# First row pair split into single rows from the second MLP product to x2, and the FFN's first expert into two one-row items

## Chip, cores and metric

One core of one Trainium2 chip runs the whole kernel in one launch. The metric is the device time of that core in microseconds (us), the median of repeated executions. A profiled execution gives the span (first to last instruction) and the trace.

## What is computed

One decoder layer on x (4 rows of 256 tokens by 128 features), with post-layernorms. Its three parts:

```
x = _layernorm(x + _L0_attn_ref(x, ...))              # HGRN block with ternary weights, then a gated MLP
x = _layernorm(x + _L0_xattn_ref(x, ctx, ctx, ...))   # one-head cross-attention over ctx, padded by length
x = _layernorm(x + _L0_ffn_ref(x, W1, b1, W2, b2, Wr, br))
# _L0_attn_ref
o = bitlinear(rmsnorm(hgrn_scan(i, f)) * swish(g), w_o)
residual = o + residual
z = bitlinear(swish(gate) * y, w_down)                # gate, y = split(bitlinear(h, w_gate)); inner width 352
return residual + z
# _L0_xattn_ref
attn = softmax(where(mask, NEG, Q K^T * scale)); return (attn V) W^T + b
# _L0_ffn_ref: 8 experts of hidden width 512, the best 2 of 8 weigh in, but all 8 are computed
h = gelu(xf W1[e] + b1[e]); out = sum_e weights[:, e] * (h W2[e] + b2[e])
```

bitlinear normalises each token, rounds it to 8 bits by its peak and multiplies by weights rounded to -1, 0, 1. The result of the first layernorm is called x1 below, that of the second x2.

## The kernel before

The 1024 tokens are 8 tiles of 128 tokens (partitions) by 128 features; a row has two tiles. Everything up to x2 works on **units**: unit 0 is rows 0 and 1 (tiles 0 to 3, the first pair), unit 1 rows 2 and 3 (tiles 4 to 7, the second pair). The FFN works on **items**, one for each pair and expert: items 0 to 7 are the first pair with experts 0 to 7, items 8 to 15 the second pair.

The order on each engine is written out by hand, in the table `ORDER` with a string for PE (TensorE), ACT (ScalarE), DVE (VectorE) and Pool (GpSimd). A word is a stage and its numbers: `x1:0` is stage x1 of unit 0, `fc1:n:c` the first product of item n for hidden chunk c (4 chunks of 128), `fc2:n:j` the second product of item n for its tile j, `gelu:n:c` the activation of a chunk, `high` and `low` its split into two fp16 parts, `combine:n` the gated addition into `acc`, `whigh:m:n` and `wlow:m:n` the split of the FFN's weights into fp16 parts, `warm:k` k matmuls on zeros into a bank nobody reads (L1552). Each engine executes its words in order, and semaphores hold a word until its inputs are there.

The late stages of a unit, in order: `down` (the MLP's second product, L1465, then on VectorE z + residual and the layernorm's statistics, L1171, L1027 to L1032, and on GpSimd the power -1/2, L598), `x1` (normalise, L1037; transpose, L1378; copy, L792), `scores` (L1479 and L1480; the row minimum, L1184), `softmax` (L797), `turn` (transposes of the probabilities, L1493; copy, L802), `attend` (L1503), `ln2` (L1195, statistics, power), `x2` (normalise, transpose; fp16 high part x2_hi, L806), `x2_lo` (low part, L1203), `x2_t` (fp32 copy for the router, L809). All of them take four tiles: two PSUM banks A and B of the unit hold a row each. `out_q`, `res`, `mlp_q`, `gate`, `z_q` are earlier stages, which the second pair passes while the first is in these.

A chunk of the FFN's first product is three matmuls of 512 columns (weights high times x2 high, low times high, high times low: L1566, L1567, L1571) into bank H[c % 2]. Its GELU is L827. The second product runs in fp32 for items 0 to 3 (L1595) and in three fp16 products per chunk from item 4 on (L1597 to L1599). ScalarE needs one table for exponentials and another for GELU; L842 loads the GELU table by an idle activation.

The order is thus one chain of stages for unit 0, with unit 1 some stages behind, then the FFN of unit 0 on TensorE with unit 1's remaining stages between its products, then the FFN of unit 1.

Of the kernel before, what the change touches and what calls it, by code (L numbers as in the profile page):

```python
# [38 lines left out]
TILE0 = tuple(row * TILES for row in ROW0)  # L39

# [42 lines left out]
SPLIT_FROM = 4  # L83


ITEMS = [(0, 4, e) for e in range(EXPERTS)] + [(4, 8, e) for e in range(EXPERTS)]
# [10 lines left out]

def first_use(n):

    t0, t1, _ = ITEMS[n]  # L100
    return [u for u in range(unit_of(t0), unit_of(t1 - 1) + 1)
            if not any(unit_of(m0) <= u <= unit_of(m1 - 1) for m0, m1, _ in ITEMS[:n])]

# [32 lines left out]
def made_by(where, n, c):  # L136
# [15 lines left out]
        fc1:1:1 fc2:0:0 fc2:0:1 fc1:1:2 fc1:1:3 fc2:0:2 fc2:0:3 turn_gates:0 fc1:2:0 fc2:1:0 mlp_q:1 bias2:0 gate0:1
        fc1:2:1 fc1:2:2 gate1:1 fc2:1:1 gate2:1 fc1:2:3 fc2:1:2 fc1:3:0 gate3:1 fc1:3:1 fc2:1:3 fc2:2:0 fc2:2:1
        fc1:3:2 fc1:3:3 fc2:2:2 z_q0:1 z_q1:1 z_q2:1 z_q3:1 fc2:2:3 fc2:3:0 down:1 fc1:4:0 fc2:3:1 fc1:4:1 fc2:3:2
        fc1:4:2 fc1:4:3 fc2:3:3 x1:1 fc1:5:0 fc1:5:1 scores:1 fc1:5:2 fc1:5:3 turn:1 fc2:4:0 attend:1 fc1:6:0
        fc1:6:1 fc2:4:1 fc2:4:2 fc1:6:2 fc1:6:3 fc2:4:3 x2:1 fc1:7:0 fc1:7:1 fc2:5:0 fc1:7:2 fc2:5:1 fc2:5:2 fc1:7:3
# [66 lines left out]
def decoder_layer(nc, x, ctx_mem, pads, lower_bound, attn_norm_w, w_i, w_f, w_g, g_norm_w, w_o,  # L223
# [13 lines left out]
    with stack:  # L237
# [1413 lines left out]
```

## Time and profile before

| what | value |
|---|---|
| median of 3 runs | 181.67 us (181.22 to 181.69) |
| the profiled execution | 181.7 us |
| its span | 179.9 us |
| TensorE clock granted | 0.999 of 2.4 GHz |
| busy: PE, DVE, ACT, POOL | 162.9, 132.0, 133.2, 71.3 us |
| matmuls on zeros | 149, 29.1 us |

Times in the rows count from the start of the span. Busy time of PE includes the matmuls on zeros, and a matmul's busy time its drain, so that matmuls that follow each other at 0.21 us show 0.38 us each. A bracket at the end of a row is the engine's idle time just before it and what ended it. Buffer numbers are left out in the names: A is A0 or A1, w_hi the high part of either weight.

### The profile page before, as it was taken

What the parts mean: (1) busy time and instruction counts of PE and PEld (TensorE: products, weight loads), DVE (VectorE), ACT (ScalarE), POOL (GpSimd) and SP (SyncE); (2) the same over time, 40 slices, a digit from 0 to 9 for tenths busy, and PEclk for the clock granted to TensorE, in tenths of its full rate; (3) what the DMA queues carried; (4) which work ended last, traced back from release to release, by engine and by line L of the source; (5) the groups of instructions that cost most, each with busy time, mean ns of one, the idle gap of its engine ahead of it and who ended that gap; (6) DMA issues with size and microseconds to landing.
All of it is one profiled execution on the core that took longest, in us unless ns stands there. A gap on an engine that the chain in (4) does not pass through costs nothing. (4 is left out here: it accounts for less than half of the span.)

```text
span 179.9 us, 4000 instructions
## 1 busy us (share of the span) xinstructions
PE 162.9 (91%) x1422; PEld 116.2 (65%) x1422; DVE 132.0 (73%) x429; ACT 133.2 (74%) x312; POOL 71.3 (40%) x74
## 2 busy tenths in 40 slices
PE   6978986999998988999999999989999999999960
PEld 2445563866664652887789757657767777777850
DVE  0678866999788878897899946797986394452594
ACT  3757758558777968998986599674698969999900
POOL 5150222045241232210020285455673876878511
PEclk9999999999999999999999999999999999999999
DMA  3989940000000000000000000000000000200002
GB/s 94 289 255 339 333 120 0 0 4 0 0 0 4 2 0 2 0 4 0 0 0 4 2 0 0 4 0 4 0 2 5 0 2 4 58 4 0 4 0 58
DMA packets 11141, 7.17 MB, mean 40 GB/s; under 512 B 906, under 2 KB 10098, under 8 KB 11122
## 3 DMA queue, kind: packets, MB, share of 16 engines
q1 hardware_dynamic: 10162, 6.47, 12.1%
q10 hardware_dynamic: 960, 0.46, 1.0%
q8 instruction: 11, 0.18, 0.4%
q14 instruction: 8, 0.07, 0.1%
HBM read 6.40 MB, written 0.52 MB: 39 GB/s over the span
## 5 line engine op out<-in xcount | busy, mean ns | idle before, releaser
L827 ACT ACTIVATE hid<-H,b_T,w_in_scale 128x512 f32<-128x512 f32 x64 | 47.6, 774 | 12.5 <-PE H L1571 12.3
L643 POOL TENSOR_TENSOR wide<-hid,h_hi 128x512 f16<-128x512 f32 x35 | 42.9, 1245 | 21.7 <-ACT h_hi L835 11.6
L1599 PE MATMUL Y<-w_hi,wide 128*128 128x128 f16 x176 | 30.9, 219 | 0.0
L1598 PE MATMUL Y<-w_lo,h_hi 128*128 128x128 f16 x176 | 30.9, 219 | 0.0
L1597 PE MATMUL Y<-w_hi,h_hi 128*128 128x128 f16 x176 | 30.9, 219 | 0.0
L1552 PE MATMUL Y<-idle 128*128 128x384 bf16 x149 | 29.1, 335 | 0.0
L1566 PE MATMUL H<-x_hi,w_hi 128*128 128x512 f16 x64 | 24.3, 379 | 0.8 <-ACT x_hi L806 0.5
L1571 PE MATMUL H<-x_lo,w_hi 128*128 128x512 f16 x64 | 24.3, 379 | 0.0
L1567 PE MATMUL H<-x_hi,w_lo 128*128 128x512 f16 x64 | 24.2, 379 | 0.0
L1552 PEld LDWEIGHTS Y<-idle 128*128 128x128 bf16 x149 | 15.2, 104 | 8.9 <-issue 1.7
L1248 DVE TENSOR_TENSOR wide<-hid,h_hi 128x512 f16<-128x512 f32 x13 | 10.8, 836 | 13.1 <-ACT h_hi L835 13.0
L1597 PEld LDWEIGHTS Y<-w_hi,h_hi 128*128 128x128 f16 x176 | 17.3, 98 | 3.0
L1598 PEld LDWEIGHTS Y<-w_lo,h_hi 128*128 128x128 f16 x176 | 17.2, 98 | 2.9
L835 ACT ACTIVATE h_hi<-hid 128x512 f16<-128x512 f32 x32 | 18.4, 620 | 0.7 <-PE Y L1599 0.6
L1599 PEld LDWEIGHTS Y<-w_hi,wide 128*128 128x128 f16 x176 | 17.2, 98 | 0.0
L1595 PEld LDWEIGHTS Y<-w_sb,hid 128*128 128x128 f32 x128 | 15.9, 192 | 1.3
L1595 PE MATMUL Y<-w_sb,hid 128*128 128x128 f32 x128 | 16.1, 275 | 0.0
L1266 DVE SCALAR_TENSOR_TENSOR acc<-Y,gate_s,acc 128x128 f32<-128x128 f32 x44 | 12.4, 339 | 1.7 <-PE Y L1599 1.1
L1571 PEld LDWEIGHTS H<-x_lo,w_hi 128*128 128x128 f16 x64 | 6.3, 98 | 8.0 <-DVE x_lo L1203 0.5
L962 DVE SCALAR_TENSOR_TENSOR w_lo<-w_sb,w_up,w_hi 128x1024 f16<-128x1024 f32 x8 | 9.9, 1280 | 0.0
L1566 PEld LDWEIGHTS H<-x_hi,w_hi 128*128 128x128 f16 x64 | 6.3, 99 | 5.0 <-ACT hid L827 1.4
L598 POOL TENSOR_TENSOR rstd<-lnv,minus_half 128x4 f32<-128x4 f32 x4 | 4.0, 1008 | 13.5 <-DVE lnv L1032 13.5
(297 smaller groups left out, 340.3 us busy)
## 6 DMA issues: line engine op xcount, KB each, us to landing
w_sb<-in_L_ffn_W SPq DMA_DIRECT2D x8, 512.0 KB, 8.0
xt<-in_x SPq DMA_DIRECT2D x2, 256.0 KB, 5.1
out<-acc SPq DMA_DIRECT2D x4, 128.0 KB, 1.8
wraw<-in_L_attn_w_gate SPq DMA_DIRECT2D x1, 320.0 KB, 5.3
ctx<-in_ctx ACTq DMA_DIRECT2D x1, 256.0 KB, 5.1
ctx<-in_ctx SPq DMA_DIRECT2D x1, 256.0 KB, 4.2
wraw<-in_L_attn_w_down SPq DMA_DIRECT2D x1, 176.0 KB, 5.2
norm_w<-in_L_attn_attn_norm_w ACTq DMA_DIRECT2D x1, 64.0 KB, 4.6
```

Source lines behind the costliest of these rows:

```text
L643: v.tensor_tensor(h_lo[:, n % 2, c, 0:cols], hid[:, n % 2, c, 0:cols], h_hi[:, n % 2, c, 0:cols], ALU.subtract).then_inc(h_lo_pool, 1)
L827: a.activation(hid[:, n % 2, c, 0:cols], H[c % HBANKS][:, 0:cols], ACT.Gelu, scale=w_in_scale[:, g, 0, l:l + 1], bias=b1_T[:, e * CHUNKS + ...
L835: a.activation(h_hi[:, n % 2, c, 0:cols], hid[:, n % 2, c, 0:cols], ACT.Copy).then_inc(h_hi_act, 1)
L1266: v.scalar_tensor_tensor(acc[:, t, :], bank, gate[:, t, e:e + 1], acc[:, t, :], ALU.mult, ALU.add).then_inc(combined, 1)
L1552: t_.matmul(warm, idle[:, 0:P], idle[:, 0:3 * P], start=True, stop=True)
L1566: t_.matmul(bank, w_hi[0][:, e, cols], x_hi, start=True, stop=False)
L1567: t_.matmul(bank, w_lo[0][:, e, cols], x_hi, start=False, stop=False)
L1571: t_.matmul(bank, w_hi[0][:, e, cols], x_lo, start=False, stop=True).then_inc(fc1_done, 1)
L1595: last = t_.matmul(bank, hid[:, n % 2, c, cols], w_sb[1][:, e, rows], start=(c == 0), stop=(c == CHUNKS - 1))
L1597: t_.matmul(bank, h_hi[:, n % 2, c, cols], w_hi[1][:, e, rows], start=(c == 0), stop=False)
L1598: t_.matmul(bank, h_hi[:, n % 2, c, cols], w_lo[1][:, e, rows], start=False, stop=False)
L1599: last = t_.matmul(bank, h_lo[:, n % 2, c, cols], w_hi[1][:, e, rows], start=False, stop=(c == CHUNKS - 1))
```

## The change

The stages `down`, `x1`, `scores`, `softmax`, `turn`, `attend`, `ln2`, `x2`, `x2_lo`, `x2_t` no longer work on the two units but on three **parts**: row 0, row 1, rows 2 and 3. So the first pair runs each of them twice, on two tiles; `x1:0` is now row 0, `x1:1` row 1 and `x1:2` the second pair. Rows 0 and 1 use banks A0 and H0, and B0 and H1. In the FFN the item of the first pair with expert 0 becomes two, item 0 (row 0) and item 1 (row 1), each of 256 columns and with banks of its own (A0 and H0, B0 and H1); every later item's number grows by one. The first stage of the router and the transposes of its gates wait for GELUs that free A0 and B0. The tables of all four engines are written anew, in the head of the program too.

```diff
+LATE_ROWS = (1, 1, 2)
+LATE, LATE_ROW0 = len(LATE_ROWS), (0, 1, 2, 4)
+LATE_PT = tuple(rows * TILES for rows in LATE_ROWS)
+LATE_TILE0 = tuple(row * TILES for row in LATE_ROW0)
+LATE_STAGES = ("down", "x1", "scores", "softmax", "turn", "attend", "ln2", "x2", "x2_lo", "x2_t")
...
-SPLIT_FROM = 4
-ITEMS = [(0, 4, e) for e in range(EXPERTS)] + [(4, 8, e) for e in range(EXPERTS)]
+SPLIT_FROM = 5
+ITEMS = [(0, 2, 0), (2, 4, 0)] + [(0, 4, e) for e in range(1, EXPERTS)] + [(4, 8, e) for e in range(EXPERTS)]
+BY_ROW = 2
...
 ORDER = {
...
-        warm:14 z_q0:0 z_q1:0 z_q2:0 z_q3:0 warm:4 down:0 o:1 warm:21 x1:0 warm:2 scores:0 sum_w:1 warm:1 turn:0
-        attend:0 out_q:1 warm:2 res:1 warm:11 x2:0 warm:2 fc1:0:0 fc1:0:1 warm:1 fc1:0:2 fc1:0:3 router:0 fc1:1:0
...
+        z_q0:0 z_q1:0 z_q2:0 z_q3:0 sum_w:1 down:0 o:1 down:1 warm:13 x1:0 warm:1 scores:0 warm:5 x1:1 turn:0
+        scores:1 attend:0 warm:1 turn:1 warm:2 attend:1 warm:3 out_q:1 x2:0 warm:2 fc1:0:0 fc1:0:1 warm:1 x2:1
+        fc1:0:2 res:1 fc1:0:3 fc1:1:0 router:0 fc1:1:1 fc2:0:0 fc1:1:2 fc1:1:3 fc2:0:1 fc1:2:0 fc2:1:0 fc1:2:1
...
-        TURN_BANKS = ((H[0], H[1]), (A[0], B[0]))
+        LATE_A, LATE_B = (A[0], B[0], A[1]), (H[0], H[1], B[1])
+        TURN_BANKS = ((H[0],), (H[1],), (A[0], B[0]))
+        FC1_BANKS = ((A[0], H[0]), (B[0], H[1]))
...
+        def fc1_bank(n, c):
+
+            return (FC1_BANKS[n] if n < BY_ROW else H)[c % HBANKS]
...
-                elif stage == "x1":
-                    transpose_tiles(B[k], x1[k], x1_ready, k).then_inc(x1T_ready, 1)
...
+            def late(k, stage):
+                if stage == "down":
+                    pe.wait_ge(qT_moved["z"], LATE_TILE0[k + 1])
+                    for j in range(LATE_PT[k]):
+                        for c, rows in DOWN:
+                            last = t_.matmul(LATE_A[k][:, j * D:(j + 1) * D], late_qT_z[k][0:rows, j, c, :], down_T[0:rows, c, :],
+                                             start=(c == 0), stop=(c == len(DOWN) - 1))
+                    last.then_inc(down_done, 1)
+                elif stage == "x1":
+                    if k == 0:
+                        pe.wait_ge(qT_moved["z"], TILE0[1])
+                    transpose_late(LATE_B[k], x1[k], x1_ready, k).then_inc(x1T_ready, 1)
...
                 elif stage == "router":
-                    pe.wait_ge(x2T_moved, k + 1)
+                    pe.wait_ge(x2T_moved, late_of(TILE0[k + 1] - 1) + 1)
+                    if k == 0:
+                        pe.wait_ge(gelu_done, CHUNKS - 1)
...
-                if n * CHUNKS + c >= HBANKS:
+                if n < BY_ROW and c == 1:
+                    pe.wait_ge(x2T_moved, n + 1)
+                if c >= HBANKS or n >= BY_ROW:
                     pe.wait_ge(gelu_done, n * CHUNKS + c - HBANKS + 1)
                 cols = slice(c * P, (c + 1) * P)
-                bank = H[c % HBANKS][:, 0:columns(n)]
+                bank = fc1_bank(n, c)[:, 0:columns(n)]
```

The tables move instructions at three places that the prediction speaks of. First, TensorE from x2 of the first pair on (B0, H0, H1, A0, A1 are banks; a row is the line, the operation, out<-in and the columns). Before:

```order
L1378 MATMUL B0<-ident,xt 128x128 x4
L1552 MATMUL Y1<-idle 128x384 x2
L1566 MATMUL H0<-x2_hi,w1_hi 128x512
L1567 MATMUL H0<-x2_hi,w1_lo 128x512
L1571 MATMUL H0<-x2_lo,w1_hi 128x512
```

and now:

```order
L1443 MATMUL H0<-ident,xt 128x128 x2
L1625 MATMUL Y1<-idle 128x384 x2
L1641 MATMUL A0<-x2_hi,w1_hi 128x256
L1642 MATMUL A0<-x2_hi,w1_lo 128x256
L1646 MATMUL A0<-x2_lo,w1_hi 128x256
L1641 MATMUL H0<-x2_hi,w1_hi 128x256
L1642 MATMUL H0<-x2_hi,w1_lo 128x256
L1646 MATMUL H0<-x2_lo,w1_hi 128x256
L1625 MATMUL Y1<-idle 128x384
L1443 MATMUL H1<-ident,xt 128x128 x2
```

Two chunks of row 0's item stand ahead of row 1's transposes, which go to H1; res:1 (four products into A1) has come behind the third chunk.

Second, ScalarE ahead of x2_hi (qT_d<-B1 is out_q:1 of the second pair, wide<-H the copy of the turned probabilities). Before:

```order
L802 ACTIVATE wide<-H0 128x512
L802 ACTIVATE wide<-H1 128x512
L702 ACTIVATE w1_hi<-w1_sb,w_up 128x1024
L714 ACTIVATE qT_d<-B1 128x512
L842 ACT_TABLE_LOAD
L842 ACTIVATE gelu_idle<-ones 128x1
L702 ACTIVATE w2_hi<-w2_sb,w_up 128x1024
L806 ACTIVATE x2_hi<-B0 128x512
```

and now:

```order
L864 ACTIVATE wide<-H0 128x512
L756 ACTIVATE w2_hi<-w2_sb,w_up 128x1024
L859 ACTIVATE prob,prob_sum<-B0,negmax 128x256 x2
L864 ACTIVATE wide<-H1 128x512
L756 ACTIVATE w1_hi<-w1_sb,w_up 128x1024
L898 ACT_TABLE_LOAD
L898 ACTIVATE gelu_idle<-ones 128x1
L768 ACTIVATE qT_d<-B1 128x512
L868 ACTIVATE x2_hi<-H0 128x256
L871 ACTIVATE x1_T<-H0 128x256
```

The table load has moved ahead of out_q:1's copy, and no copy of weights stands between that and x2_hi.

Third, VectorE between the statistics of row 0 and the second pair's residual, now:

```order
L1067 TENSOR_TENSOR ginv<-inv_out,deq_g 128x4
L1070 TENSOR_SCALAR q_d<-u,ginv 128x128 x4
L1078 SCALAR_TENSOR_TENSOR deq_o<-step_out,wmean,rroot_out 128x4
L1093 TENSOR_SCALAR xt<-u,mv1,rstd1 128x128 x2
L1283 SCALAR_TENSOR_TENSOR u<-B0,rsum,q_d 128x128 x2
L1083 BN_STATS bn1<-u 128x6 x2
L1086 BN_AGGR mv1<-bn1 128x2 x2
L1088 TENSOR_SCALAR lnv1<-mv1 128x2
L1291 SCALAR_TENSOR_TENSOR x2_lo<-H0,x2_hi 128x256
L1093 TENSOR_SCALAR xt<-u,mv1,rstd1 128x128 x2
L1291 SCALAR_TENSOR_TENSOR x2_lo<-H1,x2_hi 128x256
L1166 SCALAR_TENSOR_TENSOR res<-A1,deq_o,xt 128x128 x4
```

Before, out_q:1 stood ahead of ln2 of the pair; it now stands between row 0's statistics and its x2, and row 1's statistics, both x2_lo and row 1's x2 stand ahead of res:1.

## Rows read from the trace of the kernel before

**Rows 1.** The page, busy time of each engine (us, share, instructions)
```profile
PE 162.9 (91%) x1422; PEld 116.2 (65%) x1422; DVE 132.0 (73%) x429; ACT 133.2 (74%) x312; POOL 71.3 (40%) x74
```

**Rows 2.** Windows: length; busy PE, PEld, DVE, ACT, POOL; clock; DMA; GB/s
```profile
68.90:82.73 13.83, 13.68 (x93) 9.79 (x93) 11.76 (x38) 13.05 (x32) 3.51 (x3) 1.00 0.01 2
82.73:117.80 35.07, 34.06 (x267) 26.07 (x266) 28.01 (x87) 27.98 (x52) 10.42 (x9) 1.00 0.00 1
117.80:171.59 53.79, 53.20 (x612) 39.99 (x613) 34.33 (x92) 44.33 (x72) 36.53 (x30) 1.00 0.03 7
```

**Rows 3.** Waits of PE, 68 to 172 us: us in total, times, longest
```profile
PE B L1378 <- DVE xt L1037: 0.7, 1, 0.7
PE A L1597 <- DVE wide L1248: 0.6, 1, 0.6
```

**Rows 4.** Timeline, first pair from z to the FFN: start, us, engine, line
```profile
48.82 0.86 ACT L788 ACTIVATE qT_z<-H 128x384 bf16<-128x384 f32 x2
...
50.69 1.12 DVE L1171 SCALAR_TENSOR_TENSOR u<-A,deq_z,xt 128x128 f32<-128x128 f32 x4 [0.67 <-issue]
...
53.42 1.01 POOL L598 TENSOR_TENSOR rstd<-lnv,minus_half 128x4 f32<-128x4 f32 x1 [2.04 <-DVE lnv L1032]
...
56.00 0.60 ACT L792 ACTIVATE x_T<-B 128x512 f32<-128x512 f32 x1 [0.75 <-PE B L1378]
...
58.02 0.68 DVE L1184 TENSOR_REDUCE negmax<-A 128x2 f32<-128x512 f32 x1
...
60.67 1.23 ACT L802 ACTIVATE wide<-H 128x512 f32<-128x512 f32 x2
...
66.67 1.12 DVE L1037 TENSOR_SCALAR xt<-u,mv,rstd 128x128 f32<-128x128 f32 x4 [1.12 <-POOL rstd L598]
...
68.20 0.60 ACT L806 ACTIVATE x_hi<-B 128x512 f16<-128x512 f32 x1 [1.21 <-PE B L1378]
...
68.95 0.38 PE L1566 MATMUL H<-x_hi,w_hi 128*128 128x512 f16 x1 [0.45 <-ACT x_hi L806]
...
69.16 0.38 PE L1567 MATMUL H<-x_hi,w_lo 128*128 128x512 f16 x1
```

**Rows 5.** Timeline, other work on ScalarE and VectorE beside that chain
```profile
61.44 0.87 DVE L1014 TENSOR_SCALAR q_d<-u,ginv 128x128 f32<-128x128 f32 x4
...
61.80 1.14 ACT L702 ACTIVATE w_hi<-w_sb,w_up 128x1024 f16<-128x1024 f32 x1
...
64.46 1.28 ACT L842 ACT_TABLE_LOAD   x1
...
65.76 0.20 ACT L842 ACTIVATE gelu_idle<-ones 128x1 f32<-128x1 f32 x1
...
67.69 1.12 DVE L1110 SCALAR_TENSOR_TENSOR res<-A,deq_o,xt 128x128 f32<-128x128 f32 x4
```

**Rows 6.** Groups by form: busy us, mean ns, then idle before
```profile
L827 ACT ACTIVATE hid<-H,b_T,w_in_scale 128x512 f32<-128x512 f32 x64 | 47.6, 774 | 12.5 <-PE H L1571 12.3
...
L797 ACT ACTIVATE prob<-A,negmax 128x256 f32<-128x256 f32 x4 | 1.9, 470 | 0.8 <-DVE negmax L1184 0.8
```

**Rows 7.** Timeline of GpSimd at the end of the program
```profile
174.49 0.70 POOL L649 TENSOR_TENSOR frstd<-flnv,minus_half 128x2 f32<-128x2 f32 x1 [4.38 <-DVE flnv L1278]
```

**Rows 8.** Timeline, PE and DVE where the second pair stands among the FFN
```profile
82.73 0.32 PE L1451 MATMUL A<-gate_T,qT_d 128*128 128x352 bf16 x1
...
88.95 2.84 PE L1595 MATMUL Y<-w_sb,hid 128*128 128x128 f32 x24
...
112.25 0.43 DVE L1241 CAST h_hi<-hid 128x512 f16<-128x512 f32 x1 [1.66 <-ACT hid L827]
...
117.80 0.66 PE L1378 MATMUL B<-ident,xt 128*128 128x128 f32 x4 [0.67 <-DVE xt L1037]
118.29 0.38 PE L1566 MATMUL H<-x_hi,w_hi 128*128 128x512 f16 x1
...
124.37 0.38 PE L1566 MATMUL H<-x_hi,w_hi 128*128 128x512 f16 x1
```

More of the change, by code:

```diff
@@ L95, in unit_of, with late_of @@
     return sum(tile >= first for first in TILE0[1:UNITS])
+def late_of(tile):
+    return sum(tile >= first for first in LATE_TILE0[1:LATE])
 def first_use(n):
     t0, t1, _ = ITEMS[n]
-    return [u for u in range(unit_of(t0), unit_of(t1 - 1) + 1)
-            if not any(unit_of(m0) <= u <= unit_of(m1 - 1) for m0, m1, _ in ITEMS[:n])]
+    return [p for p in range(late_of(t0), late_of(t1 - 1) + 1)
+            if not any(late_of(m0) <= p <= late_of(m1 - 1) for m0, m1, _ in ITEMS[:n])]
 def last_item(k):
@@ L152 @@
[L152 to L156, printed above, removed]
@@ L194 @@
[L194 to L199 removed]
+        warm:13 means:0 warm:9 turn_w:0 means:1 warm:17 means:2 warm:5 in_q:0 in_deq:0 turn_w:1 warm:1 if:0 warm:7
@@ new lines @@
+    "DVE": """
+        in_u:0 means:0 in_peak:0 means:1 mean_w:0 round:0 in_var:0 mean_w:1 means:2 mean_w:2 in_q:0 round:1 round:2
+        in_peak:1 in_var:1 if:0 in_deq:0 in_q:1 swish:0 scan:0 gain:0 if:1 o:0 out_peak:0 in_deq:1 out_var:0 out_q:0
+        key_masks res:0 mlp_peak:0 mlp_var:0 gram:0 vw:0 mlp_q:0 vw:1 total_w:0 swish:1 gate0:0 gate1:0 zsq0:0
+        zsq1:0 gate2:0 gate3:0 scale_w:0 zsq3:0 zsq2:0 z_var:0 gram:1 z_inv:0 quant_z:0 scan:1 gain:1 down:0 o:1
+        x1:0 total_w:1 down:1 out_peak:1 scores:0 x1:1 scale_w:1 wlow:0:0 turn:0 out_var:1 scores:1 ln2:0 turn:1
+        out_q:1 x2:0 ln2:1 x2_lo:0 x2:1 x2_lo:1 res:1 router:0 wlow:1:0 weigh:0 mlp_peak:1 mlp_var:1 scale_gates:0
+        wlow:0:1 bias2:0 combine:0 combine:1 mlp_q:1 wlow:1:1 wlow:0:2 gate0:1 zsq0:1 gate1:1 zsq1:1 gate2:1 gate3:1
+        zsq2:1 zsq3:1 z_var:1 combine:2 z_inv:1 quant_z:1 wlow:1:2 wlow:1:3 wlow:0:3 down:2 combine:3 x1:2 high:5:0
+        high:5:1 combine:4 high:5:2 scores:2 high:5:3 high:6:0 low:5:3 high:6:1 high:6:2 turn:2 ln2:2 high:6:3 x2:2
+        low:6:3 high:7:0 high:7:1 x2_lo:2 combine:5 high:7:2 high:7:3 low:7:3 high:8:0 high:8:1 high:8:2 combine:6
+        router:1 high:8:3 low:8:3 combine:7 weigh:1 low:9:3 combine:8 final:0 low:10:3 final_apply:0 bias2:1
+        scale_gates:1 combine:9 low:11:3 combine:10 low:12:3 combine:11 low:13:3 combine:12 low:14:3 combine:13
+        low:15:3 combine:14 low:16:2 low:16:3 combine:15 combine:16 final_apply:1""",
@@ new lines @@
+    "Pool": """
+        in_u:1 in_var:0 in_var:1 gain:0 out_var:0 mlp_var:0 swish:1 root_w:0 z_var:0 gain:1 down:0 root_w:1 down:1
+        out_var:1 ln2:0 ln2:1 res:1 mlp_var:1 z_var:1 down:2 low:5:0 low:5:1 low:5:2 low:6:0 low:6:1 low:6:2 ln2:2
+        low:7:0 low:7:1 low:7:2 low:8:0 low:8:1 low:8:2 low:9:0 low:9:1 low:9:2 low:10:0 low:10:1 low:10:2 final:0
+        low:11:0 low:11:1 low:11:2 low:12:0 low:12:1 low:12:2 low:13:0 low:13:1 low:13:2 low:14:0 low:14:1 low:14:2
+        low:15:0 low:15:1 low:15:2 low:16:0 low:16:1 final:1""",
@@ L845, in _ @@
                 if what[0] == "ab":
-                    ab(*what[1:])
+                    (late if what[2] in LATE_STAGES else ab)(*what[1:])
                 elif what[0] == "round":
```

343 lines of the change are left out of this document (178 added, 165 removed).

## The prediction

> **What bounds the kernel now.** The page says it first: TensorE is busy for 162.9 of 179.9 us [rows 1], but 149 of its matmuls are idle ones that keep it awake, and nearly all of these stand before 69 us. So I read by stages. From 68.95 us, where the FFN's first product starts, the three stretches of [rows 2] have TensorE busy for 13.68 of 13.83, 34.06 of 35.07 and 53.20 of 53.79 us, at a granted clock of 1.00, that is 2.4 GHz. The waits there are few: 0.7 us for the second pair's x2 and 0.6 us before the last item [rows 3]. So the end is FFN start + TensorE's work after it + its idle time, and a change gains by starting that work sooner, if nothing later goes idle.
>
> Before 69 us it is the other way round: one chain through all engines, filled with idle matmuls. [Rows 4] are its stations for the first pair, from the quantised z (copies done at 49.68) over the residual at 50.69, the norm's power on GpSimd at 53.42, x1's copy at 56.00, the scores' reduction at 58.02, the copies of the turned probabilities at 60.67 and x2 at 66.67 to x2_hi at 68.20 and the first product at 68.95. Each handles four tiles (two rows) before the next may start.
>
> **The head (up to the quantised z).** The tables reorder it too. Followed step by step, the means of the second weights move ahead and q(in):0 comes some 0.6 us sooner; the first pair's gate is then held by ScalarE and by the second pair's swish and the gram step on VectorE, now ahead of z's inverse. I get the quantising of z at 46.9 us in both and cost the head at nothing, +-0.4 us.
>
> **The chain by rows.** I take a two-tile instruction at half of its four-tile row, with the fixed part kept where a row shows it.
> 1. Row 0's down product waits for two z copies, not four: the last two take 0.86 us [rows 4]. It is done at 49.5; VectorE, busy with scan and gain of the other pair, starts at 49.7, not 50.69. Sums, statistics and variance of two tiles take 1.4 us, the power 0.70 us on two columns [rows 7] where four took 1.01 [rows 4]: ready at 52.0. o:1 stands ahead on VectorE, x1 of row 0 is out at 52.7.
> 2. ScalarE is late here: a w_hi copy of 1.14 us [rows 5] and four squares stand ahead of x1's copy, which ends at 54.1 where the whole pair's ended at 56.60. **2.5 us ahead.**
> 3. One row of scores 1.1, reduction 0.68 [rows 4], two exponentials at 0.47 [rows 6], turning, copy and product of one row: attention of row 0 is out at 59.7. Row 1 follows some 3 us behind, in the shadow of row 0.
> 4. Row 0's statistics end at 61.35. The power is hidden: VectorE has the second pair's out_q:1 (about 1.6 us, 0.87 of it the row at 61.44 [rows 5]) ahead of x2. x2 of row 0 is out at 63.7, where [rows 4] has 66.67 to 67.8.
> 5. ScalarE again: the next w_hi copy, the GELU table (1.28 us and 0.20 for the idle GELU) and the 0.60 us copy for out_q:1 now stand directly ahead of x2_hi, which ran 2.2 us after the table before [rows 4, 5]. It starts at 65.05, takes 0.37 for 256 columns, and the first product starts at 65.45, not 68.95: **-3.5 us**.
>
> Step 5 hangs on the table load. In the trace the load at 64.46 takes 1.28 us and the activation behind it starts at 65.76, 0.02 us later [rows 5]; I keep 1.28. The Trainium skill (ScalarE: Activation LUTs, What ACT_TABLE_LOAD costs) counts about 1.38 us of drain on top, 2.66 us a switch. By that rule the gain would be smaller by 1.4 us; the trace disagrees.
>
> **After the start.** TensorE's work is the same but for what moves behind the start: res:1's four products of 128 columns and row 1's two transposes. The pair's four fp32 transposes hold TensorE from 117.80 to 118.29 [rows 8], two thus 0.25 us, and four times 128 columns are one of 512, 0.21 us [rows 4]: **+0.45 us.** Two products of 256 columns cost what one of 512 does: [rows 4] show 0.21 us from the first 512-column product to the next, so I take 0.108 for the half. The bounds are half and whole, and the whole would add 24 x 0.108 = 2.6 us; but the third stretch of [rows 2] gets 612 matmuls of 128 and 512 columns into 53.2 us, 0.087 us each, so short ones are cheaper than long ones and I take the half.
>
> **+0.6 us** is for waits in the first 17 us. ScalarE now has eight 256-column GELUs for four 512-column ones. Their price isn't shown: 0.47 (the 256-column exponential) is the nearest row from below and 0.77 (the 512-column GELU) the end above [rows 6]; I take 0.47. Before, ScalarE went from x2_hi at 68.20 to the second pair's first gate at 82.73 [rows 4, 8], 14.5 us with little pause (13.05 of 13.83 us busy [rows 2]), and had eight large GELUs in it before that gate's input. Now it has six large and eight small, 6 x 0.77 + 8 x 0.47 - 8 x 0.77 = 2.2 us more (4.6 at the upper end), and four copies of 0.37 for two of 0.60, 0.3 more: 17.0 us from 65.05, 82.05, and I add 0.6 us of new waits, since small products and small GELUs now pass each other two and two through the banks. So gate0:1 comes at 82.7, as it did before (82.73 [rows 8]), and TensorE has by then idled 1.2 us, where it had 0.6 before. What it has got done more is 0.65 us of first products (3 x 0.215) and two tiles of fp32 second products, 1.8 (three take 2.84 with their tail [rows 8]): 2.45 us ahead.
>
> **-0.5 us** is for the second pair. There TensorE idled 1.0 us between 82.73 and 117.80 [rows 2], mostly in two places: the GELU after the table load, and x2:1. One cause is a cast of h_hi ahead of ln2:1 on VectorE, which waited 1.66 us for a GELU [rows 8]; in the new order that GELU precedes the softmax. Against it, filler between gate0:1 and x2 is about a microsecond shorter in places. I follow x2 to 115.5 to 116.7 and TensorE to it at 116.5, so one half of the idle time goes.
>
> The other terms are nothing: the powers run on GpSimd, idle in between; the accumulations stay 64 tiles; no transfer moves, SP still waits for outputs only, and nine idle matmuls fewer go with the wait that they filled; if that cover were gone TensorE would stand idle, unpaid as long as the clock stays at 1.00. The tail (0.6 us of wait, then norm and store) keeps its form.
>
> Sum: -3.5 + 0.45 + 0.6 - 0.5 = -2.95. The profiled execution took 181.7 us, equal to the median 181.67, so 178.75: **178.8 us**.
>
> **Rivals.**
> - *ScalarE holds the start.* The small GELUs cost near 0.77, or row 0's copies slip behind squares and w_hi by another microsecond. For it: ScalarE is busy 13.05 of 13.83 us there [rows 2]; against: it has slack after gate0:1, where one w_hi and one GELU less stand. -1.5: 180.2 us.
> - *The table load holds ScalarE longer.* x2_hi of row 0 now comes one copy behind the load; should ScalarE need as long again as the load itself before it goes on, 1.28 us are lost: 178.75 + 1.28 = 180.0 us. [Rows 5] show 0.02 us. (It is the rule of the Trainium skill's page ScalarE: Activation LUTs, What ACT_TABLE_LOAD costs.)
> - *More is gained.* Head and chain give 0.4 more, the waits at the start grow by 0.2 only, and all 1.0 us of the second pair's idle time goes: -3.9 + 0.45 + 0.2 - 1.0 = -4.25, about 177.5 us.
> - *The second pair becomes the bound: slower.* TensorE comes to each of its steps with more work done, but res:1 starts at 68.1, later than 67.69, and is not sped up. Behind x2:2 only 2.6 us of work (one first product, three tiles of split second products) stands ahead of the first item that needs it, where 6.1 us did (118.3 to 124.37 [rows 8]). Every microsecond by which that chain slides is paid by TensorE, which waits in order. The price is the slide s on top of -2.95, and from s = 3.5 the change loses. VectorE, which serves the chain behind casts and accumulations, is idle for 7.1 of the 35.1 us [rows 2]; should over half of that go into waits in its new order, s is 3.9: 182.6 us. Against it: the pieces of filler between the chain's steps are nearly those of before.
> - *Nothing comes of it.* The chain's first station isn't the row's but the engines' order: o:1, out_q:1 and the w_hi copies that now stand inside it eat what two tiles save, or the waits at the start eat it: 181.7 us.
>
> **How the numbers follow.** Forecast 178.8 (178.0 to 179.7): 0.52. ScalarE holds the start, 180.2: 0.16. The longer table load, 180.0: 0.02. More gained, 177.5: 0.15. Nothing, within 0.3%, about what a measurement of this kernel can tell from no change: 0.07. Slower, 182.6: 0.08. So faster 0.85, same 0.07, slower 0.08. The range goes over the first four cases with the bounds of the head (0.4) and of the dearer GELU: 177.3 to 181.0, which leaves out some 0.17 to 0.2.
>
> **What would show it.** First product at 65.4 +-0.7, x2_hi right behind the out_q:1 copy; x1's first copy near 53.7; the gap behind the table load 0.02 us; 256-column GELUs near 0.47 apart; gate0:1 near 82.7; x2:2's transposes near 116.7 and TensorE's idle time after the start below 2.2 us. Wrong would be: a first product after 67, waits of TensorE on GELUs of over 1.5 us before 83 us, a wait of over 1 us at a step of the second pair, or a granted clock below 1.00 in a stretch.

## The result, and the profile after

The changed kernel takes 176.05 us (median of 4 executions, 175.81 to 177.44) where the kernel before takes 181.44 beside it (180.92 to 181.69): ratio 0.973, 95% interval 0.968 to 0.978. The forecast was 178.8 us with a range from 177.3 to 181.0: the direction is right, the gain nearly twice the one forecast, and the measured time lies 1.25 us below the range. The profiled execution took 177.44 us, span 175.6: against the 181.7 and 179.9 of before, 4.3 us less. It is one of the longer executions of the changed kernel (experiment 1). Three executions of the experiments below, of 237.9, 325.5 and 415.7 us, were slow ones and are left out of every median and range.

The stations of the first pair on VectorE and ScalarE, which answer to [rows 4, 5], with two of the small GELUs at the end, to [rows 6] (timeline: start, us, engine, line):

```profile
49.09 0.86 ACT L842 ACTIVATE qT_z<-H 128x384 bf16<-128x384 f32 x2
...
49.85 0.61 DVE L1264 SCALAR_TENSOR_TENSOR u<-A,deq_z,xt 128x128 f32<-128x128 f32 x2
...
52.28 0.60 DVE L1093 TENSOR_SCALAR q_d<-u,mv,rstd 128x128 f32<-128x128 f32 x2 [0.17 <-POOL rstd L650]
...
53.46 0.38 ACT L854 ACTIVATE x_T<-H 128x256 f32<-128x256 f32 x1
...
60.85 0.60 ACT L864 ACTIVATE wide<-H 128x512 f32<-128x512 f32 x1 [0.53 <-PE H L1583]
...
61.02 0.17 DVE L1088 TENSOR_SCALAR lnv<-mv 128x2 f32<-128x2 f32 x1
...
61.34 1.14 ACT L756 ACTIVATE w_hi<-w_sb,w_up 128x1024 f16<-128x1024 f32 x1
...
62.50 1.28 ACT L898 ACT_TABLE_LOAD   x1
...
62.68 0.60 DVE L1093 TENSOR_SCALAR xt<-u,mv,rstd 128x128 f32<-128x128 f32 x2
...
63.79 0.20 ACT L898 ACTIVATE gelu_idle<-ones 128x1 f32<-128x1 f32 x1
...
63.90 0.58 ACT L768 ACTIVATE qT_d<-B 128x512 bf16<-128x512 f32 x1
...
64.38 0.38 ACT L868 ACTIVATE x_hi<-H 128x256 f16<-128x256 f32 x1
...
67.84 0.56 ACT L883 ACTIVATE hid<-H,b_T,w_in_scale 128x256 f32<-128x256 f32 x1
...
68.28 0.57 ACT L883 ACTIVATE hid<-B,b_T,w_in_scale 128x256 f32<-128x256 f32 x1
```

TensorE at the start of the FFN, at the router, and at the second pair's first gate and x2, which answer to [rows 8]:

```profile
63.63 0.49 PE L1625 MATMUL Y<-idle 128*128 128x384 bf16 x2
64.90 0.27 PE L1641 MATMUL A<-x_hi,w_hi 128*128 128x256 f16 x1 [0.78 <-ACT x_hi L868]
65.01 0.27 PE L1642 MATMUL A<-x_hi,w_lo 128*128 128x256 f16 x1
65.27 0.28 PE L1646 MATMUL A<-x_lo,w_hi 128*128 128x256 f16 x1
65.69 0.28 PE L1641 MATMUL H<-x_hi,w_hi 128*128 128x256 f16 x1
...
67.58 0.28 PE L1646 MATMUL B<-x_lo,w_hi 128*128 128x256 f16 x1
67.99 1.06 PE L1538 MATMUL A<-wr_sb,x_T 128*128 128x8 f32 x8
...
82.25 0.31 PE L1516 MATMUL A<-gate_T,qT_d 128*128 128x352 bf16 x1
...
115.51 0.60 PE L1443 MATMUL B<-ident,xt 128*128 128x128 f32 x4
```

The three stretches of [rows 2], now from the first product to the second pair's first gate, to behind its x2, to the last item (length; busy PE, PEld, DVE, ACT, POOL; clock), and TensorE's waits in them, to [rows 3]:

```profile
64.90:82.25 17.35, 17.09 (x129) 13.46 (x130) 13.47 (x46) 15.72 (x39) 4.34 (x4) 1.00 0.01 1
82.25:117.00 34.75, 34.73 (x272) 25.71 (x271) 29.45 (x86) 28.19 (x53) 11.86 (x10) 1.00 0.00 1
117.00:167.40 50.40, 49.80 (x593) 37.90 (x591) 31.95 (x89) 41.88 (x69) 33.90 (x30) 1.00 0.03 7
```
```profile
PE A L1641 <- ACT x_hi L868: 0.8, 1, 0.8
PE A L1672 <- DVE wide L1306: 0.6, 1, 0.6
```

What to read there. The first product is at 64.90 (68.95 before), x2_hi of row 0 comes straight out of a queue of ScalarE work that has no gap from 60.85 on, and TensorE has no wait of its own between 64.90 and the last item, where it stood still for 1.01 us among the second pair's steps before. Some gaps don't count as idle, since a matmul's row holds its drain: starts that follow each other at 0.11 us elsewhere are 0.26, 0.42 and 0.41 apart behind those at 65.01, 65.27 and 67.58.

**The sum, by stretches of the two profiled executions.** I count from the start of the last z copies (48.82 before, 49.09 after).

| stretch | before | after | difference | forecast |
|---|---|---|---|---|
| start to z's last copies | 48.82 | 49.09 | +0.27 | 0 |
| to the first product | 20.13 | 15.81 | -4.32 | -3.5 |
| to gate0:1 (82.73, 82.25) | 13.78 | 17.35 | +3.57 | +3.5 |
| gate0:1 to the end | 97.17 | 93.35 | -3.82 | -2.95 |
| total | 179.9 | 175.6 | -4.3 | -2.95 |

By gate0:1 TensorE has 2.45 us of later work done, so of +3.57 only 1.12 are moved work and waits, and of -3.82 only 1.37 are a gain there.

### The profile page after: what moved, and what is told of

Its sections match the earlier page's. It is cut to its first block, busy times and chain, and to the rows that moved or that the text cites. A ratio compares the mean times of both kernels' runs of the same rounds, so it can differ in the third digit from the quotient of the medians.

```text
span 175.6 us, 4030 instructions
## 1 busy us (share of the span) xinstructions
PE 160.7 (92%) x1425; PEld 116.3 (66%) x1425; DVE 132.9 (76%) x433; ACT 134.1 (76%) x319; POOL 71.1 (40%) x76
## 4 chain that ended last, share of the span: by engine, by line
PE 68%; DVE 16%; ACT 8%; issue 3%; DMA 3%; POOLq 0%; POOL 0%; DVEq 0%; ACTq 0%
PE Y L1670 8%; PE H L1641 8%; PE H L1646 8%; PE H L1642 8%; PE Y L1672 6%; PE Y L1674 6%; PE Y L1673 6%; ACT junk L763 3%; DMA xt<-in_x 3%; PE Y L1625 2%; PE B L1436 1%; PE A L1551 1%; DVE q_d L1070 1%; PE A L1593 1%; PE A L1538 1%
## 5 line engine op out<-in xcount | busy, mean ns | idle before, releaser
L883 ACT ACTIVATE hid<-H,b_T,w_in_scale 128x512 f32<-128x512 f32 (+1 forms) x64 | 46.9, 759 | 11.3 <-PE H L1646 9.1
L697 POOL TENSOR_TENSOR wide<-hid,h_hi 128x512 f16<-128x512 f32 x35 | 41.6, 1212 | 20.6 <-ACT h_hi L891 13.1
L1625 PE MATMUL Y<-idle 128*128 128x384 bf16 x140 | 28.2, 342 | 0.0
L1641 PE MATMUL H<-x_hi,w_hi 128*128 128x512 f16 (+1 forms) x64 | 23.9, 373 | 0.1
L1646 PE MATMUL H<-x_lo,w_hi 128*128 128x512 f16 (+1 forms) x64 | 23.8, 372 | 0.0
L1642 PE MATMUL H<-x_hi,w_lo 128*128 128x512 f16 (+1 forms) x64 | 23.8, 372 | 0.0
L1625 PEld LDWEIGHTS Y<-idle 128*128 128x128 bf16 x140 | 14.4, 106 | 8.8 <-issue 2.4
L650 POOL TENSOR_TENSOR rstd<-lnv,minus_half 128x2 f32<-128x2 f32 (+1 forms) x6 | 4.9, 818 | 14.6 <-DVE lnv L1088 14.6
```

Of the source, the lines that this page charges most:

```text
L697: v.tensor_tensor(h_lo[:, n % 2, c, 0:cols], hid[:, n % 2, c, 0:cols], h_hi[:, n % 2, c, 0:cols], ALU.subtract).then_inc(h_lo_pool, 1)
L883: a.activation(hid[:, n % 2, c, 0:cols], fc1_bank(n, c)[:, 0:cols], ACT.Gelu, scale=w_in_scale[:, g, 0, l:l + 1], bias=b1_T[:, e * CHUNKS ...
L1625: t_.matmul(warm, idle[:, 0:P], idle[:, 0:3 * P], start=True, stop=True)
L1641: t_.matmul(bank, w_hi[0][:, e, cols], x_hi, start=True, stop=False)
L1642: t_.matmul(bank, w_lo[0][:, e, cols], x_hi, start=False, stop=False)
L1646: t_.matmul(bank, w_hi[0][:, e, cols], x_lo, start=False, stop=True).then_inc(fc1_done, 1)
```

## The experiments

Every kernel was timed in turns with the kernel before. "Length" is the time from the first product to the end of the span, 110.95 before and 110.70 after; "chain" the time from z's last copies to the first product, 20.13 and 15.81.

**1. The changed kernel again.** No edit.

> The changed kernel as it is, timed again, for a trace of one of its usual executions (176.0 us; the profiled one took 177.4). Theory: the 1.4 us between its executions arise before the quantised z, where it waits for inputs, or at the end, so that the stretch from the first product (64.9) to the last item has the same length as in the first trace, 102.5 us +-0.2. Rival: they are lost after the start, at a wait that comes and goes or at a lower granted clock; then that stretch is shorter by over 0.5 us in a usual execution. Time expected: 176.0 us, ratio 0.970 to 0.974.

Measured: 176.06 us (175.87 to 176.69), ratio 0.972 (0.969 to 0.975). Its profiled execution has a span of 174.3: chain 15.82, length 110.79, as in the first trace. All of the 1.4 us lie ahead of z. x lands 0.46 us sooner, and the rest is one pair of VectorE instructions. After, first trace (VectorE and GpSimd):

```profile
8.93 1.65 DVE L974 TENSOR_SCALAR wraw<-wraw 128x128 f32<-128x128 f32 x2
9.24 1.26 POOL L657 TENSOR_TENSOR u<-xt,norm_w 128x512 f32<-128x512 f32 x1
```

and in this execution:

```profile
8.62 0.52 DVE L974 TENSOR_SCALAR wraw<-wraw 128x128 f32<-128x128 f32 x2
...
9.64 0.54 POOL L641 TENSOR_SCALAR gw_half<-norm_w 128x128 f32<-128x128 f32 x1 [6.49 <-DMA norm_w<-in_L_attn_g_norm_w]
10.26 1.27 POOL L657 TENSOR_TENSOR u<-xt,norm_w 128x512 f32<-128x512 f32 x1
```

Where GpSimd's product starts between the two clips (the instructions of L974 that limit two of the weights to a range), the second ends only when the product does (10.58, product 10.50). Where the norm's weights land late, it starts behind them. The theory holds: the 1.4 us arise ahead of z.

**2. The first expert whole.** Stages by row as in the change, FFN item not.

```
-ITEMS = [(0, 2, 0), (2, 4, 0)] + [(0, 4, e) for e in range(1, EXPERTS)] + ...
+ITEMS = [(0, 4, e) for e in range(EXPERTS)] + ...
-        ... x2:0 warm:2 fc1:0:0 fc1:0:1 warm:1 x2:1 fc1:0:2 res:1 ...
+        ... x2:0 warm:3 res:1 warm:4 x2:1 warm:2 fc1:0:0 fc1:0:1 ...
```

> Only half of the change: the stages from down to x2 by rows stay, but the first expert is one item over both rows again, so that the FFN starts when both rows of x2 are there. Theory (the gain is the earlier start, and what has moved behind it is paid in full): x2_hi of row 1 ends at about 67.1, first product near 67.1 instead of 64.9, +2.2; res:1's products and row 1's transposes stand ahead of the start again, -0.5 to -0.7: 177.6 us. Rival (the item by row gives little, because its small products and GELUs cost what the earlier start gives): 176.0 to 176.5 us. Other rival (the rows' chain alone gives nothing, all comes from the item): 181 us.

Measured: 178.67 us (178.10 to 179.38), ratio 0.985 (0.982 to 0.989). Chain 18.09, so the item by row starts 2.28 us sooner, as expected; length 110.43, so only 0.3 us are given back, not 0.5 to 0.7, since the large item makes TensorE wait for its own GELUs:

```profile
PE H L1637 <- ACT hid L883: 0.8, 2, 0.6
```

So of the change's 4.6 us from z on (4.32 + 0.25), 2.6 come from the stages by row with the new order (2.04 of chain, 0.52 of length) and 2.0 from the item by row. By the medians the item by row is worth 2.6 us (178.67 against the 176.06 of experiment 1); the 0.6 us more lie ahead of z, where executions differ. Both rivals fall.

**3. The start delayed.**

```
-                a.activation(gelu_idle[:], ones[:, 0:1], ACT.Gelu)
+                for i in range(6):
+                    a.activation(gelu_idle[:, i:i + 1], ones[:, 0:1], ACT.Gelu)
```

> The changed kernel with six idle activations behind the GELU table load in place of one, which holds ScalarE, and with it x2_hi of row 0, by some 1.0 us; all else is the same. Theory (start plus work plus idle time, nothing later has slack): first product and end both later by that amount, about +1.0 us or 177.0 us, and TensorE's idle time after the start stays below 1.1 us. Rival (the second pair's chain sets the end, so that the start's gain is partly given back in waits that aren't seen because they are short): the end moves by less than half of what the start moves, 176.4 us or less.

Measured: 176.59 us (176.41 to 177.47), ratio 0.974 (0.971 to 0.977). The delay came out at half of what I meant, since idle activations follow each other at 0.1 us, not at the 0.20 of their rows:

```profile
63.39 0.67 ACT L899 ACTIVATE gelu_idle<-ones 128x1 f32<-128x1 f32 x6
```

Chain 16.26, +0.45; length 110.75; the usual execution 0.5 us above that of the changed kernel. What the start loses, the end loses, in full.

**4. The kernel before, with its late cast behind the statistics.**

```
-        ... combine:3 high:5:2 turn:1 ln2:1 x2:1 high:5:3 ...
+        ... combine:3 turn:1 ln2:1 high:5:2 x2:1 high:5:3 ...
```

> The kernel before with one cast moved: high:5:2 on VectorE from ahead of the second pair's attention residual to behind its statistics, and its low part on GpSimd behind the power. Theory (the cast, which waited 1.66 us for a GELU, caused the idle time before x2 of the second pair): the residual starts some 0.8 us sooner, the 0.7 us that TensorE waited for x2 go, and the end is 0.5 to 0.7 us earlier, 180.8 to 180.9 us, ratio about 0.997. Rival (x2 was late for other reasons, or the wait moves to the next product, which needs a GELU behind the table load): same as before, 181.4 us.

Measured: 180.94 us (180.59 to 181.62), ratio 0.998 (0.996 to 1.000). Length 110.62, 0.33 us less; of the 0.7 us that TensorE waited for x2 about half is left:

```profile
PE B L1378 <- DVE xt L1037: 0.3, 1, 0.3
PE H L1566 <- ACT hid L827: 0.3, 1, 0.3
```

The cast is a cause, and not the only one.

**5. res:1 back ahead of the first product.**

```
-        ... x2:0 warm:2 fc1:0:0 fc1:0:1 warm:1 x2:1 fc1:0:2 res:1 fc1:0:3 ...
+        ... x2:0 warm:1 res:1 fc1:0:0 fc1:0:1 warm:1 x2:1 fc1:0:2 fc1:0:3 ...
```

> The changed kernel with res:1's four products on TensorE taken back from behind the third chunk to ahead of the first, into the 0.8 us in which it waits for x2_hi of row 0; one idle matmul fewer stands there. Their input, out_q:1's copy on ScalarE, is ready 0.3 us before x2_hi. Theory (what moved behind the start is paid, and this part of it was avoidable): first product at most 0.1 us later, 0.2 us of work less behind it, 175.9 us. Rival (the products run later than x2_hi and hold the start): 176.2 us or more. Both are near what can be told apart, so the trace decides: the length from the first product to the end, 110.7 to 110.8 us in the changed kernel, should become 110.5.

Measured: 176.89 us (175.98 to 177.84), ratio 0.972 (0.968 to 0.975), no different from the changed kernel. Chain 15.82 and length 110.71, both unchanged: the products cost the start nothing, and taking them from behind it gives nothing. There they stand where TensorE waits for row 1's copies and GELUs anyway: with them gone, the gaps between starts around row 1's first products are 0.2 us larger. My 0.21 us for them were no cost.

**6. GpSimd's product held until the clips are done.**

```
                 if stage == "in_u":
+                    pool.wait_ge(wclip_ready, 2)
```

> The changed kernel with GpSimd's product of the second pair's x with the norm's weights held until VectorE has clipped the first two weights (two instructions, 0.52 us together in one execution, 1.65 in another, in which the product on GpSimd ran at the same time). Theory (the longer executions are those in which this product starts before the second clip, which then waits for its end): no execution above 176.8 us, all near 176.0; the clips take 0.52 us. Rival (the long executions come from the landing of x, 5.5 or 6.0 us, and the clips only follow): executions of 177.3 us go on to occur, one in three or four.

Measured: 176.82 us (176.47 to 177.20), ratio 0.972 (0.969 to 0.974). A miss: the clips take 0.52 us, but the product now meets the next instruction of VectorE with two inputs:

```profile
8.85 0.52 DVE L975 TENSOR_SCALAR wraw<-wraw 128x128 f32<-128x128 f32 x2
...
9.60 1.27 POOL L658 TENSOR_TENSOR u<-xt,norm_w 128x512 f32<-128x512 f32 x1
9.67 1.21 DVE L1049 SCALAR_TENSOR_TENSOR var_in<-ssu_in,tail_in 128x4 f32<-128x4 f32 x1
```

**7. The same hold in the kernel before.**

> The same hold in the kernel before. In its trace the two clips took 1.42 us beside that product, in another execution of the same head 0.35 us, with the quantised z 0.45 us earlier. Theory: its executions above 181.6 us go, all lie at 180.6 to 181.2 us, median 180.9, ratio 0.996. Rival: both kinds stay, median 181.4 to 181.7 us.

Measured: 181.26 us (180.92 to 181.64, ten executions), ratio 0.996 (0.995 to 0.998); the kernel before beside it has a median of 181.95 and executions to 182.41. The ratio is the one expected, the level 0.4 us above it. Here too the product meets var_in in the profiled execution (1.14 us), and that is cheaper than a held clip: z's last copies start 42.6 us behind the landing of x, 43.2 in the first trace of before. In the changed kernel it is 43.1 with a held clip, 42.6 in experiment 6, and 42.1 with nothing held (experiment 1).

**8. The kernel before with the new head** (tables of TensorE, ScalarE and VectorE up to z).

> The kernel before with the changed kernel's tables on TensorE, ScalarE and VectorE up to the quantised z of the first pair, and its own from there (the w_hi copies stay behind z). Theory (the new order of the head gives 0.6 to 0.7 us in executions in which the clips are not held, as a comparison of two such traces says, and nothing in the others; my prediction had it at nothing): z's copies end 0.6 us sooner at the same landing of x, 180.3 us where the kernel before has 180.9, ratio about 0.996 to 0.998. Rival (the head gives nothing by itself): same as before, 181.4 us; or the second pair, which the new head puts back, is then late for its later stages: slower, 182 us.

Measured: 181.47 us (180.46 to 182.39), ratio 0.998 (0.996 to 1.001), not to be told from no change. Chain 20.13, length 110.94. The head by itself gives nothing that can be told from noise; the interval leaves room for up to 0.8 us. My expectation compared one trace of each kernel, and executions of one kernel differ there by more than that.

**9. GpSimd's first root ahead of the product.**

```
-        in_u:1 in_var:0 in_var:1 gain:0 ...
+        in_var:0 in_u:1 in_var:1 gain:0 ...
```

> The changed kernel with GpSimd's first root (in_var:0) ahead of its product of the second pair's x (in_u:1), where the hold of the run before only moved that product on to the next instruction of VectorE with two inputs (var_in, 1.21 us for 0.16). Theory (VectorE's instructions with two inputs, or in the fast form that the clips take, stand still while GpSimd's 1.27 us product runs; behind the root it meets only instructions with one input): clips 0.52 and var_in 0.16 us, z's copies end 42.2 us or less behind the landing of x, no execution above 176.8, median 175.5 to 176.1 us. Rival (it only meets another instruction of VectorE, or delays the second pair's start): some 42.6 to 43.1 us behind x as in the others, median 176.5 us or more.

Measured: 176.20 us, six executions within 176.12 to 176.55, ratio 0.970 (0.967 to 0.973). Clips and var_in run unhindered, and z's last copies start 42.07 us behind the landing of x (the 42.2 of the expectation was read at their start as well, not at their end):

```profile
9.54 0.16 DVE L1048 SCALAR_TENSOR_TENSOR var_in<-ssu_in,tail_in 128x4 f32<-128x4 f32 x1
...
9.86 1.04 POOL L646 TENSOR_TENSOR root_in<-var_in,half 128x4 f32<-128x4 f32 x1 [0.99 <-DVE var_in L1048]
...
10.88 1.27 POOL L657 TENSOR_TENSOR u<-xt,norm_w 128x512 f32<-128x512 f32 x1
```

**10. A copy of weights out of the way of x2_hi.**

```
-        ... softmax:1 turn:1 whigh:0:2 gelu_table out_q:1 x2:0 ... whigh:1:2 whigh:1:3 whigh:0:3 ...
+        ... softmax:1 turn:1 gelu_table out_q:1 x2:0 ... whigh:0:2 whigh:1:2 whigh:1:3 whigh:0:3 ...
```

> The changed kernel with one copy of weights on ScalarE (w_hi, 1.14 us) moved from ahead of the GELU table load, some 3 us before x2_hi of row 0, to the three that stand at 76.6 us. Theory (ScalarE, not the chain through VectorE, sets the start: it works without a pause from 60.85 to x2_hi at 64.38, while x2's transposes are done at 63.9): x2_hi then waits for the transposes alone, z's first-pair copies to first product 15.4 us instead of 15.8, the end 0.4 us earlier, 175.6 us in its usual executions. Rival (the 1.1 us that ScalarE gets more behind the start make TensorE wait there, as the forecast's 0.6 us of new waits assumed): the start is 0.4 us earlier, the length from first product to end 0.4 us or more longer, time the same or 176.5 us.

Measured: 177.60 us (176.34 to 177.98), ratio 0.976 (0.972 to 0.980). Chain 15.55, 0.26 us less; length 111.40, 0.7 us more, with TensorE waiting for ScalarE at the second pair's first gate:

```profile
PE A L1516 <- ACT qT_d L768: 0.3, 1, 0.3
```

The rival holds: ScalarE, busy 15.7 of 17.35 us there, has no room for another 1.1 us.

**11. The kernel before, with the late GELU ahead of the softmax.**

```
-        PE:  x1:1 fc1:5:0 fc1:5:1 scores:1 fc1:5:2 ...      ACT: gelu:5:0 gelu:5:1 softmax:1 turn:1 gelu:5:2 ...
+        PE:  x1:1 fc1:5:0 fc1:5:1 fc1:5:2 scores:1 ...      ACT: gelu:5:0 gelu:5:1 gelu:5:2 softmax:1 turn:1 ...
```

> The kernel before with one chunk moved: the third chunk of item 5 stands ahead of the second pair's scores on TensorE and its GELU ahead of the softmax on ScalarE, as the changed kernel has it; nothing else. Theory (the idle 1.0 us of the second pair comes from that GELU, which ran behind two table loads, and held both a product and, by its cast, the residual on VectorE): TensorE's waits in that stretch fall from 1.0 to at most 0.2 us, the length from the first product to the end from 110.95 to 110.1, median 0.8 us under the kernel before, ratio 0.995. Rival (the softmax, 0.65 us later, hands its lateness on to x2): waits stay at 0.7 us or more and the time is the same.

Measured: 181.55 us (180.63 to 182.07), ratio 0.998 (0.996 to 1.001). The waits in that stretch fall to 0.2 us as expected, but the length only to 110.65, 0.30 less: TensorE now waits 0.4 us for the first GELU of the item before that product, and at the transposes of the probabilities 0.6 us more than before for the later softmax. Most of it is in gaps that matmul rows cover.

**12. Root first, and two copies of weights moved in place of one.** The third of the three copies goes to 99 us, its low part to ahead of `scores:2` on VectorE.

> The changed kernel with the root first on GpSimd (as in the ninth experiment) and two copies of weights on ScalarE moved in place of one: the copy ahead of the GELU table takes the place of one of the three at 76.6 us, and that one goes to 99 us, where ScalarE stands idle for 1.7 us, with its low part on VectorE ahead of the second pair's score reduction. ScalarE's work between x2_hi and the second pair's first gate is then that of the changed kernel. Theory (ScalarE is full in that stretch and idle later, so the 0.3 us of the start are kept only if nothing more stands there): z's copies to the first product 15.5 us, length from there 110.7 as in the changed kernel, 0.3 us under the root-first kernel: 175.9 us, all executions below 176.3. Rival (the start's gain is lost again at another wait, such as w_lo ahead of the scores): 176.2 us or more, with a TensorE wait over 0.3 us behind 82 us.

Measured: 176.54 us (176.30 to 177.02), ratio 0.972 (0.969 to 0.975). Chain 15.55 again, length 111.38: the rival again. By gate0:1 (81.40) the 0.26 us are gone already: it comes 33.13 us behind z's copies, 33.16 in the changed kernel. Ahead of it TensorE is paced by row 1 and by ScalarE. The other 0.45 us are lost at the second pair's softmax, by the wait that the rival named. TensorE's starts keep their distance from z's copies up to 101 us, and are 0.44 us late behind the transposes of the probabilities. The w_lo instruction that was put ahead of the scores' reduction took 2.18 us instead of the usual 1.28, beside three products on GpSimd (4.73 us, from 100.68). So ScalarE's first exponential waited 0.46 us for that reduction, where it waits for nothing in the changed kernel. In experiment 10, without w_lo at that place, gate0:1 to the end takes 93.36 us, as in the changed kernel (93.35).

**13. The changed kernel beside it.**

> The changed kernel as it is, beside the others on the same chip. Theory: two kinds of executions as before, 175.8 to 176.7 and above 177.0, so that its median is at or above that of the root-first order, and its spread four times as wide. Rival: the narrow spread of the root-first run was luck, and both have the same.

Measured: 177.07 us (176.63 to 177.50), ratio 0.975 (0.972 to 0.978), above the root-first kernel of experiment 12. The spread of 0.9 us is twice that of experiment 9, not four times, and the root-first kernel of experiment 12 beside it spreads by 0.7. So the rival stands: these runs do not show that the root first narrows the spread of the changed kernel. In the profiled execution it is var_in that stands still (1.08 us) while the clips take 0.57.

**14. Root first in the kernel before.**

> The kernel before with GpSimd's root first as in the ninth experiment. Theory (the hold costs the kernel before 0.5 us in its longer executions and its old head cannot use the rest): executions at 180.6 to 181.3 us, none above, ratio 0.996; the kernel changed with the same order (176.2) is then 4.8 us faster, of which some 0.3 to 0.6 come from the head. Rival (the old head gains as much from it as the new one, 1.0 us or more): 180.3 us or less, and nothing of the difference is due to the head.

Measured: 181.42 us (180.94 to 181.69), ratio 0.998 (0.997 to 1.000). The long executions are gone, but the level is higher than I said, and the ratio half of the gain expected.

## Why the prediction had the direction right and the size wrong

Two terms of the sum were too small. The start by rows was put at -3.5 us (steps 2 and 5) and measured -4.32 from z on; the second pair was put at -0.5 and measured -1.37. With these two, and 0.3 us lost in the head and the waits together, the sum comes to the profiled 177.44 us, still inside the range. What carried the median below it is the base: the sum took one execution for the median, and the changed kernel's median lies 1.4 us under its profiled execution, all of it ahead of z (experiment 1).

**Bound.** Right. The start plus TensorE's work plus its idle time is the end; a later start of 0.45 us made the end 0.5 us later (experiment 3).

**Head, 0 +-0.4.** Neither shown nor refuted as a difference between the kernels. The two profiled executions give +0.27, and experiment 8 finds no gain but leaves room for 0.8 us. With the root first in both, z's copies start 42.07 and 41.97 us behind the landing of x in the changed kernel (experiments 9 and 12) and 42.82 in the kernel before (experiment 14), which would be a gain of 0.8, from one or two traces each. Taking the head as fixed was wrong: the two traces of the changed kernel are 1.4 us apart at z.

**Steps 1, 3 and 4.** Right within 0.5 us: residual of row 0 at 49.85 (49.7), x1 out at 52.88 (52.7), statistics at 61.19 (61.35), x2 out at 63.28 (63.7). GpSimd's power on two columns took 0.70 us, as taken from [rows 7].

**Steps 2 and 5, the first term mis-sized.** x1's copy ended at 53.84 (54.1 forecast, although z was 0.3 later), x2_hi started at 64.38 (65.05), the first product at 64.90 (65.45): -4.05 for -3.5, and -4.32 counted from z. The places and the order were right, the times on ScalarE too long. Counted from z, x2_hi started 0.94 us sooner than forecast; the step from there to the first product took 0.52 where 0.40 were forecast, which leaves the 0.8. Of the 0.94, 0.53 are there at x1's copy, where the prediction gives no breakdown of the squares and the w_hi copy that stand ahead of it. Another 0.16 fit an addition of durations where rows overlap: from the w_hi copy to x2_hi the rows give 1.14 + 1.28 + 0.20 + 0.58 = 3.20 us, the starts 3.04 (61.34 to 64.38). The remaining 0.25 stay open. In the same way a 256-column GELU lasts 0.56 us and the next starts 0.44 later, so the 0.47 of the prediction fits the distance, not the duration. The Trainium skill (ScalarE: Activation LUTs, What ACT_TABLE_LOAD costs) says that activations back to back overlap by about 93 ns; these rows agree with 0.09 to 0.12. The gap behind the table load was 0.01 us, so the rival of a longer load is out. The 1.38 us of drain that the same section of the Trainium skill counts on top do not show at this place.

**Work behind the start, +0.45, and waits, +0.6.** Right in the sum: 17.35 us to gate0:1 where 17.25 were forecast, at 82.25 instead of 82.7 because the start was sooner. In the split, the 0.21 us of res:1 cost nothing (experiment 5), and the waits are larger. By the distance of starts they sit at the copies of both rows: 0.15 us at 65.27 (x2_lo of row 0) and 0.31 at 65.69 (row 0's fp32 copy), and 0.30 at 67.99 (row 1's). Half-price for 256 columns is right (0.11 us apart).

**Second pair, -0.5: the second term mis-sized.** From gate0:1 to the end the changed kernel is 3.82 us shorter; 2.45 of it is work done sooner, so the second pair gave 1.37, not 0.5. Idle time of TensorE fell from 1.01 to 0.02 us. The rest is how idle time is counted: the two waits of before, 0.67 for x2 and 0.32 for the GELU behind the table load, are 0.83 and 0.48 by the distance of starts, since the row of the matmul ahead covers their first 0.16 us. In the kernel before:

```profile
110.99 1.06 PE L1503 MATMUL B<-vw,wide 128*128 128x128 f32 x8
112.36 0.38 PE L1566 MATMUL H<-x_hi,w_hi 128*128 128x512 f16 x1 [0.32 <-ACT hid L827]
...
116.91 0.22 PE L1599 MATMUL Y<-w_hi,wide 128*128 128x128 f16 x1
```

The eight fp32 matmuls at 110.99 follow each other at 0.11 us, so the next could start at 111.88; one like that at 116.91 is followed 0.06 us later elsewhere, and the transposes came at 117.80. I had followed the chain to 115.5 to 116.7 and put x2:2's transposes at 116.7; they came at 115.51, without a wait. Experiments 4 and 11 each take one cause out of the kernel before and get 0.3 us; the whole order got over four times that. Which of its other moves gives the rest was not singled out.

**The base.** The sum was made against one execution of before that happened to equal its median. That of the changed kernel doesn't: the traces differ by 4.3 us, the medians by 5.4, and four of the first six executions of the changed kernel are 1.2 us or more shorter than the profiled one, which has a clip held for 1.1 us. The three comparisons of the two kernels give 5.39, 5.65 and 4.65 us, 0.1 to 1.1 more than the 4.57 that the traces show from z on. How much of this is the frequency of that hold, how much the landing of x (5.5 to 6.4 us in the traces) and how much the new order of the head stays open.

**The rivals.** "More is gained", at 177.5, described the pair of traces (177.44), but by another split: 0.55 for start and head, waits as forecast, and more from the second pair. ScalarE did not hold the start by small GELUs, yet it is close: one copy moved into its stretch cost 0.7 us (experiment 10). The second pair as a bound, the slower side, did not come: its steps all came with TensorE not waiting.

## What to carry to other kernels

Where one chain ahead of a saturated engine sets the start, cut its first items to the smallest unit that the saturated engine can begin with, and let the whole later chain go on behind: 2.0 of the 4.6 us from z on came here only from letting the FFN begin on one row. Add up a queue by the distance of starts, not by durations, on ScalarE as on TensorE; and look for waits in the distance of matmul starts, because busy time covers them. Before a sum rests on one execution, compare the head of two: if they differ, find the instruction that is long in one and short in the other.

## What was not expected of the hardware

A VectorE instruction stood still until the end of a GpSimd product of 1.27 us that reads two tensors. It was a clip of 128x128 (two take 0.35 to 0.57 us, then 1.42 to 1.66) in four traces, that of before among them, and var_in, 128x4 with two inputs (0.16 us, then 1.05 to 1.21), in four others. In four more (experiments 2, 4, 8 and 11) it was an instruction with one input, also 128x4 (0.15 us, then 0.67 to 1.26). So two inputs, as experiment 9's theory had it, are not what it takes. In experiment 2:

```profile
9.43 1.27 POOL L657 TENSOR_TENSOR u<-xt,norm_w 128x512 f32<-128x512 f32 x1
9.46 1.26 DVE L1041 TENSOR_SCALAR tail_in<-ssx_in 128x4 f32<-128x4 f32 x1
```

A reduction of VectorE with one input ran on beside the same product (0.95 us in experiment 1, 0.93 behind it in experiment 6). The Trainium skill (SBUF — State Buffer, Who interferes with whom) states such a lock between VectorE, where it reads two tensors or runs in a two-port mode, and GpSimd, and names tensor_scalar among the operations that can run in that mode; the trace agrees for var_in, the clips and the reduction, and no row here tells the mode. What it makes of a program's time depends on how long behind x the norm's weights land (GpSimd's first instruction, which waits for them, starts 2.6 us behind it in the first trace, 4.1 in experiment 1), and so shows as a spread between executions: 1.6 us in the kernel before (180.66 to 182.21 beside experiment 1), and 0.8 with the root first in it, where the kernel before beside it spreads by 1.5 (experiment 14).
